# Row-tiled first layer of eight experts, with a semaphore for each expert's rows

### What does this kernel compute?

```python
xf = x.reshape(-1, D)                                     # 1312 x 192
capacity = int(CAPACITY_FACTOR * N / E)                   # 205
...
buf = jnp.zeros((E + 1, capacity, D), xf.dtype).at[dest_e, dest_c].set(xf)
h = jax.nn.gelu(jnp.einsum('ecd,edf->ecf', buf[:E], w1) + b1[:, None, :], approximate=False)
o = jnp.einsum('ecf,efd->ecd', h, w2) + b2[:, None, :]
y_exp = o[routes, dest_c]
y = jnp.where(keep[:, None], y_exp, xf)
out = y * prob_max[:, None]
```

### What was edited?

The 192 contracted rows of a first-layer chunk are cut into 128 and 64, no longer into 96 and 96. Six matmuls of 128 rows are followed by six of 64 rows, in turn on array rows 0 to 63 and 64 to 127 and into different PSUM banks. For that the rows are transposed as two overlapping sets of 128 columns, and the weights are loaded by six transfers for each expert, each in runs of 128 words. PSUM banks 2 to 7 are shared differently among neighbouring experts, with other waits on GELU. Each expert's copy has its own semaphore. The matmuls of zeros before the experts are 20, not 36, and wait for the ninth of the eleven scatters. The cast of the token numbers stands behind the PSUM copy of expert 1's rows.

```diff
-WARM = (20, 24, 36)
+WARM = (20, 24, 20)
...
+            def load_first_layer(dst, e0, e1, what):
+                whole = dst[:, :, 0:F].rearrange("p e (f k c) -> p e f k c", k=2, c=P)
+                rest = dst[:, :, F:].rearrange("p e (f c) -> p e f c", c=P)
+                src = w1[:, e0:e1].rearrange("p e h (f k c) -> p e h f k c", k=2, c=P)
+                cut = D - P
+                for e in range(e1 - e0):
+                    load(whole[0:DC - cut, e, :, 0], src[cut:, e, 0, :, 0], what)
+                    load(whole[DC - cut:, e, :, 0], src[:, e, 1, :, 0], what)
+                    load(whole[0:DC, e, :, 1], src[:, e, 0, :, 1], what)
+                    load(whole[DC:, e, :, 1], src[0:P - DC, e, 1, :, 1], what)
+                    load(rest[0:cut, e], src[0:cut, e, 0, :, 0], what)
+                    load(rest[cut:, e], src[P - DC:, e, 1, :, 1], what)
...
-            load(w1_a[:, :, :, :], w1[:, 0:HE], "ffn_in")
+            load_first_layer(w1_a, 0, HE, "ffn_in")
...
-            load(w1_b[0:DC], w1[:, HE:], "ffn_in2")
+            load_first_layer(w1_b, HE, EXP, "ffn_in2")
...
-                     "xe_first" if e == 0 else "xe_in")
+                     "xe_in%d" % e)
...
-                                        oob_is_err=False).then_inc(s["scat"], 16)
+                                        oob_is_err=False).then_inc(s["scat_near" if t == T - 3 else "scat"], 16)
...
+        def h_of(e, f):
+
+            q = (FC // 2 * e + f // 2) % FC
+            return bank(2 + 2 * (q // 2) + f % 2)[:, SLOTS * (q % 2):SLOTS * (q % 2 + 1)]
+
+        def chunks_of(e):
+
+            return [f for p in ((0, 1, 2), (1, 2, 0))[e % 2] for f in (2 * p, 2 * p + 1)]
...
             def expert_turn(e):
-                if e <= 1:
-                    pe.wait_ge(s["xe_first" if e == 0 else "xe_in"], 16 if e == 0 else 16 * (EXP - 1))
+                pe.wait_ge(s["xe_in%d" % e], 16)
...
-                for f in range(FC):
-                    if e >= 2 and f % 2 == 0:
-                        pe.wait_ge(s["h_ok"], 3 * (e - 2) + f // 2 + 1)
-                    for c in range(2):
-                        last = mm(bank(2 + 3 * (e % 2) + f // 2)[:, SLOTS * (f % 2):SLOTS * (f % 2 + 1)],
-                                  w1_of(e)[:, c, P * f:P * (f + 1)], xeT[0:DC, e % 2, c, :], start=(c == 0), stop=(c == 1))
+                if e >= 2:
+                    pe.wait_ge(s["h_ok"], 3 * (e - 1))
+                for n, f in enumerate(chunks_of(e)):
+                    if n == 4 and e >= 1:
+                        pe.wait_ge(s["h_ok"], 3 * (e - 1) + (3 if e % 2 else FC // 2))
+                    mm(h_of(e, f), w1_of(e)[:, P * f:P * (f + 1)], xeT[:, e % 2, 1 - f % 2, :],
+                       start=(n not in (2, 3)), stop=True, skip_group_check=True)
+                for f in chunks_of(e):
+                    half = slice((D - P) * (f % 2), (D - P) * (f % 2 + 1))
+                    last = mm(h_of(e, f), w1_of(e)[half, F + P * (f // 2):F + P * (f // 2 + 1)], xeT[half, e % 2, f % 2, :],
+                              start=False, stop=True, skip_group_check=True)
                     if f % 2:
                         last.then_inc(s["h_mm"], 1)
...
-            pe.wait_ge(s["slot_ok"], 2)
+            pe.wait_ge(s["scat_near"], 16)
             warm(WARM[2])
...
             keep_expert(0)
-            dve.wait_ge(s["xe_in"], 16 * (EXP - 1))
+            keep_expert(1)
+            for e in range(EXP):
+                dve.wait_ge(s["xe_in%d" % e], 16)
             v.tensor_copy(whose, xe[0:LANES, :, :, 2 * D]).then_inc(s["whose_ok"], 1)
-            keep_expert(1)
-            dve.wait_ge(s["ffn_in2"], 48)
+            dve.wait_ge(s["ffn_in2"], 16 * (6 * NB2 + 2))
```

More of the change, by code:

```diff
@@ L151, in fusion_kernel @@
         zeros = sb("zeros", [P, P], bf16)
-        w1_a = sb("w1_a", [DC, HE, 2, F])
+        w1_a = sb("w1_a", [P, HE, F + F // 2])
         w2_a = sb("w2_a", [P, HE, FC, D])
@@ L211, in fusion_kernel @@
         cut(None)
-        w1_b = cut(NB2 * 2 * F).rearrange("p (e c f) -> p e c f", e=NB2, c=2)
+        w1_b = cut(NB2 * (F + F // 2)).rearrange("p (e f) -> p e f", e=NB2)
         b2_s = cut(EXP * D).rearrange("p (e d) -> p e d", e=EXP)
@@ L250, in w1_of @@
         def w1_of(e):
-            return w1_a[:, e] if e < HE else w1_b[0:DC, e - HE]
+            return w1_a[:, e] if e < HE else w1_b[:, e - HE]
         def w2_of(e):
             return w2_a[:, e] if e < HE else w2_b[:, e - HE]
-        names = ("wint_ok lgT_mm lgT_ok m0_read yint_ok v_int h_in0 h_in1 h_in2 xe_first oe_read cst_in emb_in "
-                 "w_in bias_in txt_in ffn_in ffn_in2 zeroed v_out v_in v_zero xe_in oe_out0 oe_out1 scat "
+        names = ("wint_ok lgT_mm lgT_ok m0_read yint_ok v_int h_in0 h_in1 h_in2 oe_read cst_in emb_in "
+                 "w_in bias_in txt_in ffn_in ffn_in2 zeroed v_out v_in v_zero oe_out0 oe_out1 scat scat_near "
                  "stored pool_zero emb_mm emb_sb var_ok std_ok xn_ok xnT_mm xT_ok wdeq_ok wproj_ok wT_mm wT_ok "
@@ L264, in fusion_kernel @@
                  "half_b k_at qx_done x_done pow_done tie_ok whose_ok kpair_ok s0_copy s0_low s0_sum s0_max").split()
+        names += ["xe_in%d" % e for e in range(EXP)]
         s = {n: sem(n) for n in names}
@@ L325, in _ @@
                 load(out[P * t:P * t + rows(t), :], obuf[0:rows(t), t, :], "stored")
-            sp.wait_ge(s["scat"], 16 * T)
+            sp.wait_ge(s["scat"], 16 * (T - 1))
+            sp.wait_ge(s["scat_near"], 16)
             for e in range(EXP):
                 load(xe[0:LANES, e], slots[e * ROOM:(e + 1) * ROOM, :].rearrange("(p a) d -> p a d", a=2),
-                     "xe_first" if e == 0 else "xe_in")
+                     "xe_in%d" % e)
         @block.gpsimd
@@ L704, in expert_turn @@
                     for a in range(2):
-                        last = tr(bank(0)[0:DC, SLOTS * c + HALF * a:SLOTS * c + HALF * (a + 1)],
-                                  xe[0:HALF, e, a, DC * c:DC * (c + 1)], ident[0:HALF, 0:HALF])
+                        last = tr(bank(0)[:, SLOTS * c + HALF * a:SLOTS * c + HALF * (a + 1)],
+                                  xe[0:HALF, e, a, (D - P) * c:(D - P) * c + P], ident[0:HALF, 0:HALF])
                 last.then_inc(s["xeT_mm"], 1)
@@ L711, in expert_in @@
                 if e == 0:
-                    pe.wait_ge(s["ffn_in"], 48)
+                    pe.wait_ge(s["ffn_in"], 16 * (6 * HE + 2))
                 if e == HE:
-                    pe.wait_ge(s["ffn_in2"], 48)
-                for f in range(FC):
-                    if e >= 2 and f % 2 == 0:
-                        pe.wait_ge(s["h_ok"], 3 * (e - 2) + f // 2 + 1)
-                    for c in range(2):
-                        last = mm(bank(2 + 3 * (e % 2) + f // 2)[:, SLOTS * (f % 2):SLOTS * (f % 2 + 1)],
-                                  w1_of(e)[:, c, P * f:P * (f + 1)], xeT[0:DC, e % 2, c, :], start=(c == 0), stop=(c == 1))
+                    pe.wait_ge(s["ffn_in2"], 16 * (6 * NB2 + 2))
+                if e >= 2:
[9 more added lines that the diff above has]
+                              start=False, stop=True, skip_group_check=True)
                     if f % 2:
@@ L920, in _ @@
             for e in range(EXP):
-                for f in range(FC):
+                for n, f in enumerate(chunks_of(e)):
                     if f % 2 == 0:
-                        act.wait_ge(s["h_mm"], 3 * e + f // 2 + 1)
+                        act.wait_ge(s["h_mm"], 3 * e + max(n // 2 + 1, 2))
                         if e >= 2:
                             act.wait_ge(s["oe_mm"], e - 1)
-                    last = A(hT[:, e % 2, f, :], bank(2 + 3 * (e % 2) + f // 2)[:, SLOTS * (f % 2):SLOTS * (f % 2 + 1)],
-                             ACT.Gelu, bias=b1_s[:, e, f:f + 1])
+                    last = A(hT[:, e % 2, f, :], h_of(e, f), ACT.Gelu, bias=b1_s[:, e, f:f + 1])
                     if f % 2:
@@ L1336, in keep_expert @@
                     dve.wait_ge(s["h_mm"], 3 * (e - 1))
-                v.tensor_copy(xeT[0:DC, e % 2], bank(0)[0:DC, 0:2 * SLOTS].rearrange("p (c n) -> p c n", c=2)
+                v.tensor_copy(xeT[:, e % 2], bank(0)[:, 0:2 * SLOTS].rearrange("p (c n) -> p c n", c=2)
                               ).then_inc(s["xeT_ok"], 1)
             keep_expert(0)
-            dve.wait_ge(s["xe_in"], 16 * (EXP - 1))
+            keep_expert(1)
+            for e in range(EXP):
+                dve.wait_ge(s["xe_in%d" % e], 16)
             v.tensor_copy(whose, xe[0:LANES, :, :, 2 * D]).then_inc(s["whose_ok"], 1)
-            keep_expert(1)
-            dve.wait_ge(s["ffn_in2"], 48)
+            dve.wait_ge(s["ffn_in2"], 16 * (6 * NB2 + 2))
             for e in range(EXP):
```

### Where does the old version spend its time?

One profiled execution on the slowest core, in us unless ns is written; L12 is line 12 of the kernel. 1 busy time (PEld: TensorE's weight loads), 2 busy tenths in 40 slices (PEclk: granted clock), 3 DMA queues, 4 the chain that ended last, 5 costly groups with the idle time before them and its releaser, 6 DMA issues.

```text
span 380.2 us, 5104 instructions
## 1 busy us (share of the span) xinstructions
PE 237.5 (62%) x1791; PEld 184.9 (49%) x1791; DVE 254.8 (67%) x760; ACT 184.1 (48%) x283; POOL 65.3 (17%) x65
## 2 busy tenths in 40 slices
PE   7969918342663366663322454864583989999991
PEld 2747606221352255552222342323331889999980
DVE  1779787799759999999997788968960011123111
ACT  1331127986196999999999731153000132222310
POOL 5000000598000000000000024000384001111232
PEclk9989965555555555555555556995569589999997
DMA  8669300121000000000000299600055900000000
GB/s 261 210 195 240 121 0 2 50 51 8 3 0 2 1 0 2 0 3 1 0 3 0 62 207 282 278 2 1 2 187 181 223 2 17 18 9 12 8 17 21
DMA packets 15408, 25.47 MB, mean 67 GB/s; under 512 B 7926, under 2 KB 12681, under 8 KB 14806
## 3 DMA queue, kind: packets, MB, share of 16 engines
q1 hardware_dynamic: 13830, 21.80, 20.6%
q0 software_dynamic: 1440, 2.74, 2.2%
q10 hardware_dynamic: 112, 0.59, 0.5%
HBM read 17.89 MB, written 7.68 MB: 67 GB/s over the span
## 4 chain that ended last, share of the span: by engine, by line
ACT 23%; PE 21%; DVE 18%; issue 7%; DMA 3%; SPq 2%; POOL 1%; DVEq 0%; ACTq 0%; POOLq 0%
PE ps L731 8%; PE ps L719 8%; ACT region L850 5%; ACT region L857 5%; ACT region L840 4%; ACT probsT L873 3%; ACT region L865 3%; DMA share<-slots 3%; DVE attn L1319 2%; SPq L279 2%; ACT probsT L874 1%; DVE region L1164 1%; DVE region L1175 1%; DVE ymax L1207 1%; PE ps L672 1%
## 5 line engine op out<-in xcount | busy, mean ns | idle before, releaser
L926 ACT ACTIVATE attn<-ps,b_s 128x206 f32<-128x206 f32 x48 | 18.1, 429 | 83.9 <-PE ps L719 83.9
L1164 DVE SCALAR_TENSOR_TENSOR region<-region,sc 128x164 f32<-128x164 f32 x123 | 40.3, 379 | 1.4 <-ACT region L850 1.3
L548 PE MATMUL ps<-sel_b,attn 9*128 9x492 bf16 x41 | 18.9, 587 | 34.8 <-ACT region L840 32.8
L352 POOL TENSOR_TENSOR region<-region 128x984 f32<-128x984 f32 (+1 forms) x11 | 23.1, 2125 | 64.5 <-ACT region L813 64.4
L357 POOL TENSOR_TENSOR obuf<-obuf,bproj_b 128x192 f32<-128x192 f32 (+1 forms) x11 | 6.2, 586 | 133.6 <-DVE obuf L1247 133.6
L1337 DVE COPY attn<-ps 96x412 f32<-96x412 f32 x8 | 4.7, 583 | 36.1 <-PE ps L705 20.0
L372 POOL DMA_INDIRECT out_dram<-attn,whose x16 | 15.1, 943 | 70.8 <-DVE attn L1356 68.3
L719 PE MATMUL ps<-attn,region 96*128 96x206 f32 x144 | 26.1, 337 | 0.0
L435 PE MATMUL ps<-zeros 128*128 128x512 bf16 x80 | 23.8, 471 | 2.5 <-DVE slot L1301 1.3
L719 PEld LDWEIGHTS ps<-attn,region 96*128 96x128 f32 x144 | 25.2, 189 | 0.0
L555 PE MATMUL ps<-attn 32*128 32x164 f16 (+1 forms) x216 | 25.1, 338 | 0.0
(11 more groups left out here) (216 smaller groups left out, 602.2 us busy)
## 6 DMA issues: line engine op xcount, KB each, us to landing
region<-w_dram SPq DMA_DIRECT2D x2, 3456.0 KB, 23.4
slots<-empty SPq DMA_DIRECT2D x1, 2702.0 KB, 15.2
share<-slots SPq DMA_DIRECT2D x8, 337.8 KB, 7.2
w_a<-w_dram SPq DMA_DIRECT2D x2, 1152.0 KB, 17.5
cst<-consts_dram SPq DMA_DIRECT2D x1, 1090.5 KB, 10.3
out_dram<-obuf SPq DMA_DIRECT2D x10, 96.0 KB
share<-x_dram SPq DMA_DIRECT2D x1, 864.0 KB
region<-b_dram SPq DMA_DIRECT2D x1, 768.0 KB, 28.6
```

Of the source, the lines that this page charges most:

```text
L352: pool.tensor_tensor(esum[t % 2][:, 0:n], dabs[t % 2][:, 0:n], acopy[t % 2][:, 0:n], ALU.add).then_inc(s["s0_sum"], 1)
L548: return mm(bank(j)[:, 0:HG * N], nbT[32 * j:32 * j + 3 * HG, P * t:P * (t + 1)], sel_b[32 * j:32 * j + 3 * HG, :], start=start, stop=True ...
L926: last = A(hT[:, e % 2, f, :], bank(2 + 3 * (e % 2) + f // 2)[:, SLOTS * (f % 2):SLOTS * (f % 2 + 1)], ACT.Gelu, bias=b1_s[:, e, f:f + 1])
L1164: last = v.scalar_tensor_tensor(bufs["e", k][:, ks], bufs["w", k][:, ks], sc[:, 28:29], bufs["pw", k].bitcast(bf16)[:, ks], ALU.add, ALU.mult,
```

### How long did it take before?

| | before |
|---|---|
| time, median of 3 | 383.13 us |
| the profiled execution's own time | 382.04 us |
| its span | 380.2 us |
| TensorE matmul busy | 237.5 us (62%) |
| VectorE busy | 254.8 us (67%) |
| ScalarE busy | 184.1 us (48%) |
| GpSimd busy | 65.3 us (17%) |
| mean granted TensorE clock | 0.693 of full speed |
| copies of the experts' rows (`share<-slots`), median from issue to landing | 7.2 us |
| loads of the six later experts' weights (`region<-w_dram`), median to landing | 23.4 us |

### Did it help?

Faster: a run takes 2.3% less time than it did.

| | before | after |
|---|---|---|
| time, median of 10 runs each | 379.9 us (377.01 to 384.29) | 370.68 us (368.51 to 375.81) |
| ratio | | 0.977, 95% interval 0.973 to 0.981 |
| the profiled execution's own time, its span | 382.04, 380.2 us | 368.06, 366.3 us |
| matmul busy | 237.5 us | 221.0 us |

The change makes the kernel 2.3% faster, 8.7 us of 379.9 (0.023 x 379.9; by the interval 7.2 to 10.3 us); the two medians differ by 9.2 us. The interval begins at 1.9%, so the kernel is clearly faster, but that it is faster by over 2% isn't settled. The ratio leaves out executions more than 1.5% above the fastest of their kernel (three of ten before, two after), which is where the 383.74 us of the last experiment would fall.

A forecast was written before the change was run, and what follows sets the result against it. TensorE was taken to set the expert stage's end, after first waiting for data. About 7 us from the early experts and 5.2 us from six later ones, some 12 us, gave 371 us, range 365 to 377.5.

The forecast's parts named there:

- the early experts: Experts 0 and 1: without the wait for other copies, expert 1's first layer ends near 305, not 312.2: about 7 us gained.
- the zeros: Warm-up before expert 0: twenty matmuls from 289.4 to 296.1 us, 1.3 us past the rows' arrival, leaving the clock full.
- The forecast's other case: Clock in the expert stage: if it stays low, only the 5 us remain.
- expert 1 need not wait for the copies: Expert 1's transpose: no wait for the other copies, first layer ending near 305 us; part of the about 7 us.
- row groups overlap: First layer: 12 full and 12 half-row passes, the halves overlapping in two row groups, cost about 19 passes, 3.3 us.
- the six later experts: First layers of six later experts: row tiling gains 0.87 us each, 5.2 us.
- The slower case: First-layer weights, 48 short-run transfers, come late for expert 2 and row groups do not overlap: about 391 us; slower, chance 0.03.

The follow-up runs named there:

- the last experiment: The kernel before, unchanged, profiled once more for a third profile: 383.74 us.

### Why the time was right and the gain was not

**The main cause.** The kernel is 8.7 us faster by the ratio (0.977; the medians went from 379.9 to 370.68 us) by two parts of about the same size. One is row tiling: with its part alone the kernel took 374.7 us against 380.69 before (ratio 0.988, or 4.6 us, with an interval of 1.5 to 7.8). Twelve passes of 64 rows cost 1.25 us where twelve of 128 rows cost 2.09, and from the start of expert 1's first layer to the end it is 67.5 us with row tiling, against 72.4 without, where the clock is full. The other is the earlier start of expert 1: with its own semaphore, the late zeros (20 matmuls behind the ninth scatter) and the moved cast alone the kernel took 376.5 us (ratio 0.991, or 3.3 us, 1.9 to 4.6), and from the first scatter to expert 1's first layer it is 29.4 to 30.0 us with them, against 33.5 to 34.4 in the kernel before. In the traces the two are 4.8 and 4.0 us, 8.8 in all, against a profile of the kernel before in which expert 1 met the full clock.

**Right: the time, and partly by luck.** 370.68 us was measured, 371 forecast. But that was two errors that cancel: the forecast took 12 us off a median of 383.13 us from three runs, and ten runs of the kernel before gave 379.9, of which 9.2 us went by the medians. The forecast gave 0.83 to "faster by over 2%"; the interval of the ratio, 0.973 to 0.981, leaves that open.

**Wrong in size: the early experts, "about 7 us gained".** The step took expert 1's slow first layer, 6.14 us, and the end of it at 312.2 us for what the kernel before always does. It was one execution. In two more profiles that layer took 4.46 and 7.75 us, as the granted clock stayed up or fell between experts 0 and 1. Where the layer would end with the change was forecast well: 305 us, 33.1 us after the first scatter, against 33.0 measured. But in the kernel before it ends 40.4 us after the first scatter in the execution that was read, 7.3 us later, and 37.9 in the one with the full clock, 4.9 us later. Of the 7.3 us, 2.5 were thus the clock's chance. The same 2.5 us, with a scatter that began 2.6 us earlier in the profile after, make the two profiled spans differ by 13.9 us and not by 8.8.

**Right: the zeros.** They were put at 289.4 to 296.1 us, 17.5 to 24.2 us after the first scatter; they ran from 17.6 to 23.6, the clock was full from then on (granted 1.00), and experts 0 and 1 took 3.61 us each. With 36 zeros at the old place put back in the kernel after, expert 0 took 6.50 us, but the clock rose during it and expert 1 took 3.61 again: expert 1 started 2.8 us later in the trace, and the time was 372.18 us, 1.5 above, which the noise does not tell from nothing. The forecast's other case, a low clock that leaves only 5 us of gain, left that rise out: with the low clock for expert 0 the kernel kept a ratio of 0.980, or 7.6 us.

**Right: expert 1 need not wait for the copies, but the gain hangs on the zeros too.** With that wait put back alone the kernel took 377.12 us, 6.4 above; in the trace that is 4.5 us of later start, and 2.2 us because the clock fell in 3.74 us of idling. These 6.4 us are not the semaphore's own share: with the zeros at their old place it took the row-tiled kernel from 374.7 to 372.2 us only, and the late zeros with the old wait made it slower, 377.1 against 374.7. The forecast added the two up as one step and did not say that one of them without the other can lose. The moved cast was not taken apart from the two.

**Right: row groups overlap; nearly right: the six later experts.** Twelve half-row passes were put at 7 whole ones (19 passes in all) and took 7.2, so a first layer takes 3.34 us (forecast 3.3). The 5.2 us forecast for six experts left out that the transposes behind them take 0.50 us, not 0.36. With 0.71 us for each it is 4.3. On entering and on leaving the half-row matmuls the weight loads stand idle for 0.25 us with nothing in the profile to wait for. The transposes' new width isn't the cause: behind the zeros they take 0.37 us, with 128 columns as with 96. The Trainium skill ("TensorEngine Tiling (Array Packing)", Key Properties) says that a change of the tiling mode drains the engine; the 0.25 us and the 0.14 us on the transposes agree with it, and no run here shows the drain by itself.

**The slower case did not come near.** It was that the weights come late for expert 2; its 391 us were given without a sum, and no run shows them. The loads of the later experts, 36 of the 48 short transfers among them, took some 33 us where they took 28 before, and ended at about 248 us, long before expert 2's first layer at 306.8.

### What carries over to other kernels?

Before a gain is summed from one profile, look at which of its terms hang on the granted clock, and get a second profile of the unchanged kernel: here one term swung by 3.3 us between executions. Work that keeps the clock up pays only if what follows it is on the critical path and comes before the clock falls again; in front of a matmul that is hidden behind a transfer it can even move the low clock to where it costs (377.1 us with late zeros and the old wait, 374.7 with early ones). Matmuls of 64 contracted rows, alternated between two row groups and two PSUM banks, are worth 1.67 of whole ones here, less 0.14 us on the transposes behind them.

### What I had not expected of the hardware

After the 36 zeros, which end at the full clock, 6.2 to 6.9 us of idling brought expert 0 to 1.2 GHz in all five profiles with the old zeros, and 3.74 us of idling did the same to expert 1 where it waited for all copies. But the clock also fell in the short gaps around the transposes of expert 1, when it had only just risen during expert 0: with 0.58 and 0.85 us of waiting for the copies it fell to 1.2 GHz in two profiles of the kernel before, in the first of them only some 0.7 us after TensorE had taken up work again; with 0.20 us in the third and 0.52 us with row tiling alone it stayed up (0.67 or 0.68 us for the copy out of PSUM came on top in each). The same kernel thus ran 24 equal matmul records in 4.46, 6.14 or 7.75 us. The Trainium skill ("TensorE: Matmul & The Clock Gate", Part 1: The HAM clock gate) says that the number of slow matmuls at a start varies among executions of one kernel; these profiles show the like between two layers, with up to 3.3 us between executions. Whether the length of the gap decides it isn't shown: 0.52 and 0.58 us are close, and four profiles are few. It stays open.
